# Marks, other work and planes in that order in a step, six pieces of room, and the packed bytes copied by ScalarE

### Which function is being tuned?

```python
deg = jnp.clip(jnp.sum(adj, axis=1, keepdims=True) + 1.0, 1.0, None)
h_neigh = (adj @ X + X) / deg
z = jnp.concatenate([X, h_neigh], axis=1) @ W + b
out = jax.nn.relu(z)
out = out / jnp.maximum(norm(out), 1e-12)
y = layernorm(X + out)
h = y
for k in range(2):
    h = jnp.tanh(jnp.concatenate([adj @ h, h], axis=1) @ W1[k])
return layernorm(y + h)
```

### What was edited?

`raw` gets room for six pieces, numbered through. ScalarE copies the packed bytes to `packed`, behind both counts of the step, where VectorE did. VectorE's step is now: both marks of step n, the other work that is due (`beside`), then the planes of step n; before, it marked the halves of step n+2 before and behind the expansion of step n+1. TensorE's program, and everything behind the 128 steps, stay as they were.

```diff
+SLOTS = 6
+PIECES = 2 * ALL
...
-        raw = sb("raw", [P, 4, 2 * BLK], F32)
+        raw = sb("raw", [P, SLOTS, 2 * BLK], F32)
...
-                        if J + k > 0:
-                            sp.wait_ge(counted, 4 * (J * NB + k) + (u - 3))
-                            sp.wait_ge(marked, 4 * (J * NB + k) + (u - 3))
-                        sp.dma_start(raw[:, u, :].rearrange("p (q c) -> p q c", q=2),
-                                     adj_t[J, I, :, 2 * u:2 * u + 2, :]).then_inc(raw_landed[u], 16)
+                        piece = 4 * (J * NB + k) + u
+                        if piece >= SLOTS:
+                            sp.wait_ge(counted, piece - SLOTS + 1)
+                            sp.wait_ge(marked, piece - SLOTS + 1)
+                        sp.dma_start(raw[:, piece % SLOTS, :].rearrange("p (q c) -> p q c", q=2),
+                                     adj_t[J, I, :, 2 * u:2 * u + 2, :]).then_inc(raw_landed[piece % SLOTS], 16)
...
-            def count(J, k, u):
-                act.wait_ge(raw_landed[u], J * (16 * NB) + 16 * (k + 1))
-                piece = 4 * (J * NB + k) + u
+            def count(piece):
+                act.wait_ge(raw_landed[piece % SLOTS], 16 * (piece // SLOTS + 1))
                 if piece > 1:
                     act.wait_ge(counted, piece - 1)
-                act.activation(signs[:, u % 2, :], raw[:, u, :].bitcast(U32), ACT.Sign,
+                act.activation(signs[:, piece % 2, :], raw[:, piece % SLOTS, :].bitcast(U32), ACT.Sign,
                                accum_out=nonzero[:, piece:piece + 1]).then_inc(counted, 1)
...
+            def save_pack(n):
+                J, s = divmod(n, STEPS)
+                act.wait_ge(pack_done, n + 1)
+                act.activation(bytes_of(J, ORDERS[J][s // 2], s % 2), ps_pack[:, :], ACT.Copy).then_inc(pack_saved, 1)
...
-                    count(J, k, 2 * h)
+                    count(2 * (J * STEPS + s))
                     if J == 0 and s == 0:
                         save_x_turn(1)
                     if J == 0 and h == 0 and 0 < k < NB - 1:
@@ -389,7 +396,8 @@
                         save_y(J - 1, s)
                     if J > 0 and s == TURN_STEP + 1:
                         save_y_turn(J - 1)
-                    count(J, k, 2 * h + 1)
+                    count(2 * (J * STEPS + s) + 1)
+                    save_pack(J * STEPS + s)
...
-            def save_pack(n):
-                J, s = divmod(n, STEPS)
-                dve.wait_ge(pack_done, n + 1)
-                dve.tensor_copy(bytes_of(J, ORDERS[J][s // 2], s % 2), ps_pack[:, :]).then_inc(pack_saved, 1)
 
...
-            for pair in range(2):
-                mark(0, pair)
-            dve.wait_ge(consts, 2)
-            dve.tensor_scalar(ident8[:, :].bitcast(U8), ident[:, :], 64.0, None, ALU.mult).then_inc(ident8_ready, 1)
-            dve.wait_ge(own_weights_landed, OWN_WEIGHTS)
-            split_own(0, 0)
-            split_own(0, 1)
-            for pair in range(2):
-                mark(1, pair)
-            save_pack(0)
-            expand(0)
-            for n in range(ALL):
-                J, s = divmod(n, STEPS)
-                if n + 2 < ALL:
-                    mark(n + 2, 0)
-                if n + 1 < ALL:
-                    save_pack(n + 1)
-                    expand(n + 1)
-                if n + 2 < ALL:
-                    mark(n + 2, 1)
-                if J == 0 and s == 0:
+            def beside(n):
+
+                if n == 0:
+                    dve.wait_ge(consts, 2)
+                    dve.tensor_scalar(ident8[:, :].bitcast(U8), ident[:, :], 64.0, None, ALU.mult).then_inc(ident8_ready, 1)
+                    dve.wait_ge(own_weights_landed, OWN_WEIGHTS)
+                    split_own(0, 0)
+                    split_own(0, 1)
+                    return
+                if n == 1:
                     split_own(1, 0)
                     split_own(1, 1)
+                J, s = divmod(n - 1, STEPS)
                 if J == 0 and 2 <= s < STEPS - 2:
                     split_own(s // 2 + 1, s % 2)
                 if s == STEPS - 1:
@@ -946,6 +937,13 @@
                     if s == TURN_STEP + 3:
                         save_own(J - 1)
 
+            for n in range(ALL):
+                mark(n, 0)
+                mark(n, 1)
+                beside(n)
+                expand(n)
+            beside(ALL)
```

### Where does the old version spend its time?

How to read it: one execution, slowest core, us unless ns; L and a number is a source line. 1 busy time by engine, 2 the same in 40 slices (tenths; PEclk the granted TensorE clock), 3 DMA queues, 4 the chain that set the end, 5 groups by cost and what they waited for, 6 DMA issues and landing times. The chain is left out here.

```text
span 1195.8 us, 27662 instructions
## 1 busy us (share of the span) xinstructions
PE 1046.6 (88%) x11154; PEld 786.0 (66%) x11154; DVE 865.3 (72%) x2598; ACT 555.1 (46%) x600; POOL 99.5 (8%) x88
## 2 busy tenths in 40 slices
PE   4888777777788887899889899889999999999996
PEld 4777767776777776778778777736655554444443
DVE  4888996996896797799599599583555446666664
ACT  3677776774776676676676587402110000000000
POOL 2121110110010001011001011020000000000001
PEclk8998998998998999899999899989999999999998
DMA  7999998998897898898899699300000000000000
GB/s 260 390 364 380 387 406 327 377 408 335 323 408 306 335 407 323 317 409 350 320 400 401 232 395 406 138 1 1 1 1 1 1 1 10 10 9 10 9 10 19
DMA packets 87600, 274.69 MB, mean 230 GB/s; under 512 B 21936, under 2 KB 21936, under 8 KB 87472
## 3 DMA queue, kind: packets, MB, share of 16 engines
q1 hardware_dynamic: 84928, 272.27, 59.4%
q10 hardware_dynamic: 2544, 0.62, 0.2%
HBM read 270.78 MB, written 2.10 MB: 228 GB/s over the span
## 5 line engine op out<-in xcount | busy, mean ns | idle before, releaser
L355 ACT ACTIVATE signs<-raw 128x2048 uint8<-128x2048 uint32 x256 | 487.6, 1906 | 103.7 <-DMA raw<-in_adj 103.7
L796 DVE TENSOR_SCALAR marks<-raw 128x2048 uint8<-128x2048 f32 x256 | 314.3, 1229 | 97.5 <-DMA raw<-in_adj 95.6
L573 PE MATMUL accx<-parts,planes 128*128 128x193 bf16 x4096 | 377.7, 252 | 5.6 <-issue 5.6
L573 PEld LDWEIGHTS accx<-parts,planes 128*128 128x128 fp8e4 x4096 | 350.0, 100 | 8.3 <-issue 6.2
L525 PE MATMUL ps_pack<-pow,marks 128*128 128x64 bf16 x4096 | 148.7, 197 | 105.3 <-DVE marks L796 105.2
L525 PEld LDWEIGHTS ps_pack<-pow,marks 128*128 128x128 fp8e4 x4096 | 140.3, 101 | 130.3 <-issue 122.1
L964 DVE TENSOR_SCALAR ring<-packed 128x256 uint32<-128x256 uint32 (+1 forms) x864 | 174.8, 278 | 67.4 <-PE accx L672 41.7
L815 DVE TENSOR_SCALAR planes<-packed 128x128 uint32<-128x128 uint32 x1024 | 151.6, 222 | 4.4
L672 PE MATMUL accx<-ring,x_pair 128*128 128x512 fp8e4 x640 | 139.6, 379 | 0.0
L802 DVE CAST packed<-ps_pack 128x512 uint8<-128x512 f32 x128 | 87.7, 686 | 39.5 <-PE ps_pack L525 38.8
L672 PEld LDWEIGHTS accx<-ring,x_pair 128*128 128x128 f16 x640 | 62.7, 98 | 74.1
(11 more groups left out here) (103 smaller groups left out, 610.9 us busy)
## 6 DMA issues: line engine op xcount, KB each, us to landing
raw<-in_adj SPq DMA_DIRECT2D x256, 1024.0 KB, 8.2
out<-result SPq DMA_DIRECT2D x7, 256.0 KB, 2.6
zpart<-in_x SPq DMA_DIRECT2D x6, 256.0 KB, 7.9
zpart<-in_x ACTq DMA_DIRECT2D x2, 256.0 KB, 12.3
out<-result SPq DMA_DIRECT2D x2, 128.0 KB, 2.0
w_own<-in_L_gnn_W ACTq DMA_DIRECT2D x4, 16.0 KB, 8.1
w_own<-in_L_gnn_W SPq DMA_DIRECT2D x4, 16.0 KB, 7.8
bias<-in_L_gnn_b ACTq DMA_DIRECT2D x1, 32.0 KB, 7.4
```

The costliest lines, as they stand in the source:

```text
L355: act.activation(signs[:, u % 2, :], raw[:, u, :].bitcast(U32), ACT.Sign, accum_out=nonzero[:, piece:piece + 1]).then_inc(counted, 1)
L573: mm = pe.matmul(row_products(J, h)[:, q, 0:PARTS], planes[:, h, a, q * P:(q + 1) * P], parts[:, I * TB + a, 0:PARTS], start=k == 0 and a ...
L796: dve.tensor_scalar(out_ap.bitcast(U8), raw[:, u, :], 1.0, 64.0, ALU.is_equal, ALU.mult).then_inc(marked, 1)
```

### How long did it take before?

| | us |
|---|---|
| median of three runs (1194.34 to 1196.11) | 1194.74 |
| the profiled execution, its own time | 1197.67 |
| its span | 1195.8 |
| PE busy | 1046.6 (88%) |
| DVE (VectorE) busy | 865.3 (72%) |
| ACT (ScalarE) busy | 555.1 (46%) |
| transfers of `raw`, share of the 16 DMA engines | 59.4% |
| `ps_epi<-w_own,featT` and `<-w_y,agg` (L617, L620), 16 products each in a row, in one block row | 392.31 to 396.00 |
| ACT idle before `signs` for a transfer / for `featT<-ps_epi` L377 until PE | 103.7 / 90.9 |

### What was expected?

A closed loop of 5.5 us a step, above the transfers' 5.14, bounds streaming: 700 + 44 + 31 + 8 + 10 + 8 + 11 = 812 us against 764. Taking somewhat less than the sum, 1238 us, 8 in 10 between 1205 and 1275.

### Did it help?

The kernel now needs 2.2% more time.

The changed kernel takes 1219.86 us (median, 1219.34 to 1222.56) against 1194.54 us for the kernel before in the same comparison. The ratio is 1.0218, with a 95% interval of 1.0196 to 1.0239: slower by 25.3 us. The profiled execution took 1220.24 us, its span is 1218.4 us.

A forecast was written before the change was run, and what follows sets the result against it.

The forecast's parts named there:

- the closed loop of the order: Streaming stage: two marks, pack, ScalarE's copy, expansion and handoffs take about 5.5 us a step, 700 us over 128 steps.
- The four handoffs: Between the engines in each streaming step: 0.05 to 0.1 us each, counted within the 5.5 us step.
- ScalarE's wait for the turn: Near block-row ends: ScalarE's packed copy comes 6 us late behind the turned y in 7 rows, 44 us.
- The saved y sum: Behind TensorE's small products: packed copy 5 us late in 6 rows, 31 us; next half 1 us, 8 in all.
- The clock's 8 us: Streaming stage: the lower clock after stalls at the turned y and y sum adds some 8 us.
- Row 0: First block row: its turns and own products add some 10 us.
- 11 of start: Start of the streaming stage: 11 us added to the stage's sum.
- a rebate: Whole kernel: somewhat less than the sum was taken, since some steps before have the same clock losses; 1238 us expected.
- The stage before: Streaming of the adjacency in the kernel before the change: lasts until about 764 us.
- The way in which it might have been faster: Streaming stage: loop at 5.2 us, late turns at half cost; stage ends at 737, kernel 1168 us; chance of faster 0.12.
- this gain: Streaming stage: ScalarE stands 9 and 8 us per block row, freeing no room; six pieces would help if orders stayed loose.
- What VectorE saved: Streaming steps: 0.69 us less VectorE work a step, which would help if the orders stayed loose.

### Why the forecast of slower was right, and where its sum was off

**The main cause.** The changed kernel is slower because it ties each step of VectorE to a copy by ScalarE that stands behind ScalarE's own waits for TensorE. Put together from runs that differ by one thing each (but for the second, where the packed copy went to ScalarE and the waits behind it at once): six pieces of room alone took 1129.5 us (65 us off the kernel before); with ScalarE copying the packed bytes, but not behind its waits for the turned y and the y sum, 1132.6 (3 us back); VectorE's new order on top, 1161.0 (28.5 us back); and ScalarE's copies of the turned y and of the y sum in front of the packed copy, as the change has them, 1219.9 (58.8 us back). That is -65 + 3 + 28.5 + 58.8 = +25.3 us. The waits in front of the copy are the largest part of the loss, the closed loop of the order the second. The parts depend on each other, so another way through the runs gives other sizes: the new order costs 39.2 us where VectorE copies (1129.5 to 1168.7), and the waits in front of the copy cost 41.7 us where VectorE keeps the old order (1132.6 to 1174.3).

**That the order closes a loop was right; its length was set too high.** The prediction took 5.5 us a step for two marks, pack, copy and expansion. The changed kernel's packs start 5.36 us apart (318.74, 324.10 us), with 1.13 + 0.63 + 1.10 + 2.50 us between the parts. Its parts, 2.4 + 1.1 + 0.6 + 1.18 = 5.28 us, measured 5.23 together. The four handoffs, an estimate of 0.05 to 0.1 us each or 0.2 to 0.4 in all, came to 0.13 us: 0.14 from the marks to the pack, 0.04 and 0.03 around the copy, and the marks start 0.08 us before the expansion's end. Over 127 steps 5.36 us give 681 us, not 700: 19 us, the largest part of the 22 us by which the stage was put too long. In a loop that repeats 128 times a tenth of a microsecond is 13 us.

**That ScalarE's wait for the turn enters the loop was right, size included.** The forecast had the packed copy 6 us late behind the turned y in 7 rows, 44 us. The step behind the turn takes 11.2 us in five rows and 12.6 in two; with the copies that wait moved behind the packed copy it takes 5.35 and, in the last two rows, 5.8. That is 5 x 5.8 + 2 x 6.8 = 43 us. Moving ScalarE's three copies of a block row behind packed copies, with no work added or taken away, took 58.8 us off the changed kernel, which shows the cause and not only the size: by the distances of the packs 43 us for the turn, 9 for the slower steps behind it, 10 for the first steps of a row, less 2 in row 0.

**The saved y sum was put too high.** The forecast had ScalarE's wait for the y sum delay the packed copy by 5 us in 6 rows and by 1 us in the next half, 31 + 8 us. The step with TensorE's 32 small products takes 8.8 us instead of 5.4 (7.1 in the first of the rows), in the changed kernel as in those where no wait of ScalarE's stands before the packed copy: it is TensorE's own 3.7 us of products, 19 us in 6 rows, and room alone pays it too. Only the next steps, 6.9 us instead of 5.4, are ScalarE's wait, 10 us. So the path was wrong here for the greater part, and the sum is 29 us instead of 39.

**The clock's 8 us were nearly right.** TensorE stands 6.5 us at the turn, the granted clock behind it is 0.50 and the pack takes 1.86 us instead of 1.09; the second steps behind the turns were 0.8 to 2.5 us longer than in the kernel with the waits moved, 9 us in 7 rows. The Trainium skill, "TensorE: Matmul & The Clock Gate", section "What's actually happening", says that the throttled clock is the default and that activity releases it. The trace agrees: 0.50 behind the empty stretch, and 1.00 from 320 to 340 us, where TensorE works 15.2 of 20 us.

**Row 0 was put too low.** 10 us were forecast for its turns and own products; with 16.4 us between the first two packs it is 17.6 us above 16 steps of 5.36. It is no loss against the kernel before, though, whose row 0 took 107.0 us where the changed kernel's takes 103.3.

**The sum.** 681 + 43 + 29 + 9 + 18 + 11 of start = 791 us, where the last pack starts at 790.3. The forecast was 812, and 1238 us for the kernel after a rebate; 1219.9 was measured. The loop and the y sum were 29 us too high together and row 0 was 8 too low, which hid part of it. The stage before was put at 764 us, where its last pack starts at 767.0. So the added time was forecast as 43 us and is 25: the way came out for the reasons given, and the size was 18 us too large. The way in which it might have been faster, a loop of 5.2 us and turns at half their price, did not come about: 5.36 us, and the turns at their full price.

**What became of the gain.** That the kernel before lost its time at the ends of the block rows, where ScalarE stood for TensorE and freed no room, was right: with six pieces of room alone ScalarE still stands 7.34 us at a turn, but transfers and marks go on, the DMA share of the stage rises from 0.93 to 1.00, and 65 us are gained. The forecast gave this gain no number of its own. In the new order the same room is worth 3.8 us (1223.6 with four pieces, 1219.9 with six), because the loop takes 5.36 us a step where the transfers need 5.14, and the waits come on top: the pieces lie there, landed, and wait. The Trainium skill, "Perfetto Trace Analysis", section "Identifying Performance Opportunities", says that the same gap repeating for a stretch can mean that there is too little room in SBUF or PSUM. That fits the kernel before, whose count waited 103.7 us for transfers and which gained 65 us by more room. It does not fit the changed kernel: TensorE's gap before a pack (1.59 us at 318.74 and at 324.10) comes again and again, 146.0 us in all, while the marks wait only 7.8 us for transfers, and with four pieces it is 146.3 us. What the wait is for tells the two apart.

**What VectorE saved was worth little.** 84 us of its busy time went, and it now idles 224.6 us for the copy. With the room and the new order, VectorE's copy gave steps of 5.45 us and 1168.65 us, ScalarE's with no wait in front of it 5.36 and 1161.04: at best 8 us. With the old order it is 3 us the other way.

### What carries over to other kernels?

Before moving a small operation to an emptier engine, write down what stands in front of it in that engine's program: it inherits every wait there, and so does everyone who waits for it. Let one stage run a step ahead of the next, or the stages add up to a loop whose length no buffer in front of it changes; so when more room and a new order come together, measure them apart, for here the room gained 65 us and the new order, with nothing else changed, took 39 of them back. A wait that cannot be avoided goes behind the copy that others wait for: moving three short copies of each block row there was worth 59 us.

### What did the runs show of the hardware that was not expected?

Two of the handoffs between engines in this loop are shorter than the 0.05 to 0.1 us that were assumed, and one is longer: from the end of ScalarE's copy to the start of VectorE's expansion 0.03 us (319.87 + 0.60 to 320.50), from the modelled end of the pack to ScalarE's copy 0.04 us, from the marks to the pack 0.14 us. The transfers are busy all through the stage while VectorE and ScalarE both read every piece: with room alone the DMA share is 1.00 and the mean 392 GB/s from 20 to 697 us, with slices at 408, where the kernel before had 0.93 and 356 GB/s in its stage.
